# First stage of a graph network: one-hots in two large steps of each sort pass, normalise operations spread singly, statistics further ahead

### What is the reference?

```python
h = jnp.maximum(_layernorm(x, axis=-1), 0.0)        # x: 50000 x 128
xx = _resmlp(h, res_w1[0], ...)                     # every node
xs, xp, xd = (_resmlp(h, res_w1[i], ...)[idx_j] for i in (1, 2, 3))   # 12500 edges
s = xx + segment_sum(gs * xs, idx_i)
p = segment_sum(gp * xp[:, None, :], idx_i); d = segment_sum(gd * xd[:, None, :], idx_i)
pa, pb = split(dot(p, w_pp), 2); da, db = split(dot(d, w_pd), 2)
y = s + (pa * pb).sum(-2) + (da * db).sum(-2)
out = x + _resmlp(y, res_w1[4], ...)
# _resmlp(x) = dot(silu(x + dot(silu(dot(silu(x), w1) + b1), w2) + b2), wout)
# idx_i = src, idx_j = dst
```

### What does the change do?

A pass makes its one-hots in two block steps of 49 instead of seven of 14, and its chunks begin four block steps after its first one-hots instead of ten: at steps 4 and 53 instead of 10 and 60. In a step with one-hots, and the one after, ScalarE normalises all four tiles of a block; in others VectorE takes two. The 20 normalise operations of a batch of four blocks, in two steps before, are spread over four from the fifth batch on (the fourth over three), single operations between statistics, picks and one-hots. A block's statistics are taken nine steps ahead instead of seven. The ranks of a chunk are computed ahead of the reading of counts.

```diff
@@ -95,7 +95,7 @@
 
     NX = 14
     CH = 7
-    OH = 14
+    OH = 49
     T = -(-E // P)
     CHUNKS = T // CH
     assert CHUNKS * CH == T
@@ -270,7 +270,7 @@
             m = 0
             BANK_X = (psum[0], psum[1], psum[2], psum[6])
             BANK_A, BANK_COUNT, BANK_RUN, BANK_O = psum[3], psum[4], psum[5], psum[7]
-            passes = (Pass(0, 0, 8, 10, by_low), Pass(1, 50, 58, 60, by_src))
+            passes = (Pass(0, 0, 2, 4, by_low), Pass(1, 49, 51, 53, by_src))
             LN_OPS = 20
             batches = [(0, 2), (2, 2)] + [(b, min(4, NB - b)) for b in range(4, NB, 4)]
 
@@ -300,22 +300,19 @@
 
             def stats_at(k):
 
-                blocks = (2 * k + 2, 2 * k + 3) if k < 5 else (k + 7,)
+                early = ((2, 3), (4, 5, 6, 7), (8, 9), (10, 11), (12, 13), (14,), (15,))
+                blocks = early[k] if k < len(early) else (k + 9,)
                 return [b for b in blocks if b < NB]
 
-            def parts_at(k):
-
-
-                if k == 0:
-                    return [(1, p) for p in range(8)]
-                if k == 2:
-                    return [(2, p) for p in range(8)]
-                todo = []
-                for B in range(3, len(batches)):
-                    p = k - (batches[B][0] - 3)
-                    if p in (0, 1):
-                        todo += [(B, 4 * p + i) for i in range(4)]
-                return todo
+            def norm_steps_at(k):
+
+
+                for B, (b, n) in enumerate(batches):
+                    first, steps = ((0, 1), (0, 1), (1, 1), (3, 3))[B] if B < 4 else (b - 5, 4)
+                    if B and first <= k < first + steps:
+                        each = -(-LN_OPS // steps)
+                        return [(B, i) for i in range(1, LN_OPS + 1) if (i - 1) // each == k - first]
+                return []
 
             def by_scalar(b):
 
@@ -485,7 +482,7 @@
                         if hi == TB:
                             last.then_inc(st_done, 1)
 
-                    def ln_part(B, part):
+                    def norm_step(B, i):
 
 
                         b, n = batches[B]
@@ -494,57 +491,44 @@
                         t = [lnt[:, q, i, 0:w] for i in range(6)]
                         mean, r, nb = means[:, q, 0:w], rnorm[:, q, 0:w], nbias[:, q, 0:w]
                         V_ = nc.vector
-                        if part == 0:
...
-                        elif part == 7:
...
+                        needs = {4: 1, 5: 2, 6: 4, 7: 6, 8: 6, 9: 7, 10: 9}.get(i, i - 1 if i > 10 else 0)
+                        if needs:
+                            dve.wait_ge(ln_done, at0 + needs)
+                        if i == 1:
...
+                        elif i == 20:
...
                     def centre(b):
@@ -597,9 +581,11 @@
                         dve.wait_ge(s_digit, 3 * n + 3)
                         nc.vector.tensor_reduce(corr[:, :], equal[:, :, :, :].rearrange("p c j i -> p (c j) i"), AX.X, ALU.add).then_inc(s_corr, 1)
 
-                    def onehots(ps, k):
-                        for t in ps.made(k):
+                    def onehots(ps, k, between):
+                        for n, t in enumerate(ps.made(k)):
                             last = nc.vector.tensor_scalar(onehot[:, t, :], digits_h[:, :], digit_f[:, t:t + 1], None, ALU.is_equal)
+                            if n % 2:
+                                between()
                         last.then_inc(s_oh, 1)
 
                     def totals(ps):
@@ -610,7 +596,7 @@
                         dve.wait_ge(s_scan, 2 * ps.n + 2)
                         nc.vector.tensor_tensor(base[:, :], upto[:, :], total[:, :], ALU.subtract).then_inc(s_base, 1)
 
-                    def picks(ps, c, half):
+                    def picks(ps, c, half, between):
                         n = ps.n
                         dve.wait_ge(s_run, n * CHUNKS + c + 1)
                         for j in ((0, 1, 2, 3), (4, 5, 6))[half]:
@@ -643,41 +630,46 @@
                     nc.vector.tensor_scalar(before_h[:, :], column[:, 0:P], part[:, 0:1], None, ALU.is_gt).then_inc(s_dve, 1)
                     for b in (0, 1):
                         stats(b, 0, TB)
-                    for part_ in range(8):
-                        ln_part(0, part_)
+                    for i in range(1, LN_OPS + 1):
+                        norm_step(0, i)
                     digits(passes[0])
 
                     for k in range(NB):
-                        blocks, todo = stats_at(k), parts_at(k)
+                        blocks, todo, pick = stats_at(k), norm_steps_at(k), picks_at(k)
+
+                        def next_norm_step():
+
+                            if todo:
+                                norm_step(*todo.pop(0))
                         centre(k + 1)
-                        for b in blocks[:1]:
-                            stats(b, 0, TB)
-                        rectify(k + 1)
-                        for b in blocks[1:]:
-                            stats(b, 0, TB)
-                        for B, p in todo[:1]:
-                            ln_part(B, p)
-                        pick = picks_at(k)
+                        for b in blocks:
+                            for j in range(TB):
+                                stats(b, j, j + 1)
+                                if k >= 7:
+                                    next_norm_step()
+                            if b == blocks[0]:
+                                rectify(k + 1)
+                        if not blocks:
+                            rectify(k + 1)
                         if pick:
-                            picks(*pick)
-                        for B, p in todo[1:2]:
-                            ln_part(B, p)
+                            picks(*pick, next_norm_step)
                         for ps in passes:
                             if k == ps.onehots and ps.n:
                                 digits(ps)
                             if len(ps.made(k)):
-                                onehots(ps, k)
+                                onehots(ps, k, next_norm_step)
                             if k == ps.onehots + T // OH:
                                 corrections(ps)
+                        while todo:
+                            next_norm_step()
+                        if pick:
+                            ranks(*pick)
+                        for ps in passes:
                             if k == ps.bases:
                                 dve.wait_ge(s_count, ps.n + 1)
                                 nc.vector.tensor_copy(counts_h[:, :], BANK_COUNT[:, 0:LOW]).then_inc(s_counts, 1)
                             if k == ps.bases + 1:
                                 totals(ps)
-                        for B, p in todo[2:]:
-                            ln_part(B, p)
-                        if pick:
-                            ranks(*pick)
                         if k == 9:
                             for j in range(TB):
                                 nc.vector.tensor_scalar(trash_by_tile[:, j:j + 1], part[:, :], float(N + (1 + j) * P), None, ALU.add)
@@ -806,8 +798,6 @@
                                 if ps.n == 0 and g == 0:
                                     pe.wait_ge(s_dve, 2)
                                 counts(ps, g)
-                            if k == ps.bases:
-                                seeds(ps)
                         if 0 <= k - 2 < NB:
                             pe.wait_ge(s2_done, k - 1)
                             nc.tensor.matmul(BANK_X[(k - 2) % 4][:, :], w2_sb[:, m, :], s2[:, (k - 2) % 3, :], start=False, stop=True,
@@ -820,6 +810,9 @@
                                 last = nc.tensor.matmul(BANK_O[:, j * P:(j + 1) * P], s3[:, (k - 3) % 3, j * P:(j + 1) * P], wo_sb[:, m, :],
                                                         start=True, stop=True)
                             last.then_inc(o_done, 1)
+                        for ps in passes:
+                            if k == ps.bases:
+                                seeds(ps)
             return stored
 
         def rows_of(k):
```

More of the change, by code:

```diff
@@ L496, in ln_part @@
                         V_ = nc.vector
-                        def after(i):
-                            dve.wait_ge(ln_done, at0 + i)
-                        if part == 0:
+                        needs = {4: 1, 5: 2, 6: 4, 7: 6, 8: 6, 9: 7, 10: 9}.get(i, i - 1 if i > 10 else 0)
+                        if needs:
+                            dve.wait_ge(ln_done, at0 + needs)
+                        if i == 1:
                             dve.wait_ge(st_done, b + n)
                             V_.tensor_tensor(t[1], st[:, :, 1], st[:, :, 4], ALU.subtract).then_inc(ln_done, 1)
+                        elif i == 2:
@@ L503, in ln_part @@
                             V_.tensor_tensor(t[0], st[:, :, 1], st[:, :, 4], ALU.add).then_inc(ln_done, 1)
+                        elif i == 3:
```

(27 more changed lines are left out.)

### What does the profiler show before the change?

One profiled execution on the slowest core, in us unless ns is written; L12 is line 12 of the kernel. 1 busy time (PEld: TensorE's weight loads), 2 busy tenths in 40 slices (PEclk: granted clock), 3 DMA queues, 4 the chain that ended last, 5 costly groups with the idle time before them and its releaser, 6 DMA issues. The chain is left out here.

```text
span 1355.0 us, 23283 instructions
## 1 busy us (share of the span) xinstructions
PE 1161.4 (86%) x6835; PEld 783.0 (58%) x6835; DVE 674.1 (50%) x2446; ACT 771.2 (57%) x1445; POOL 459.1 (34%) x423
## 2 busy tenths in 40 slices
PE   4976668698668666499999999999993999999998
PEld 2654445476445444166666666666671666666665
DVE  9966456597446541155556655555562122222222
ACT  3855456587556445155555555555540666666665
POOL 3055444302454452415555655555442000000000
PEclk9988878799788778699999999999996999999999
DMA  7654435565445323113333333333332788888875
GB/s 223 213 185 153 143 125 182 197 202 193 142 136 185 118 94 112 36 19 56 55 55 54 47 55 53 53 55 55 65 61 58 235 261 257 257 256 259 261 255 204
DMA packets 162765, 190.56 MB, mean 141 GB/s; under 512 B 57956, under 2 KB 82444, under 8 KB 162413
## 3 DMA queue, kind: packets, MB, share of 16 engines
q1 hardware_dynamic: 124636, 144.39, 35.3%
q0 software_dynamic: 23920, 19.29, 8.7%
q10 hardware_dynamic: 14112, 25.70, 5.0%
HBM read 93.01 MB, written 96.30 MB: 140 GB/s over the span
## 5 line engine op out<-in xcount | busy, mean ns | idle before, releaser
L1140 POOL DMA_INDIRECT node_sums<-rowout,row_i x98 | 155.1, 1583 | 194.3 <-ACT rowout L1407 171.8
L896 DVE TENSOR_TENSOR rowout<-bank,xin 128x512 f32<-128x512 f32 x98 | 67.8, 692 | 248.1 <-PE bank L974 248.1
L820 PEld LDWEIGHTS bank<-wo_sb,s 128*128 128x128 f32 x784 | 111.6, 208 | 112.7 <-issue 112.6
L820 PE MATMUL bank<-wo_sb,s 128*128 128x128 f32 x784 | 115.1, 294 | 54.6 <-ACT rowout L752 36.5
L430 POOL DMA_INDIRECT edges_by_src<-pay,rank_i x98 | 97.6, 996 | 164.4 <-DVE rank_i L629 123.2
L430 POOL DMA_INDIRECT edges_by_low<-pay,rank_i x98 | 96.9, 989 | 129.0 <-DVE rank_i L629 102.2
L618 DVE SCALAR_TENSOR_TENSOR picked<-bank,onehot 128x256 bf16<-128x256 f32 x196 | 71.8, 420 | 135.7 <-PE bank L775 93.5
L974 PEld LDWEIGHTS bank<-wo_sb,s 128*128 128x128 f32 x784 | 102.8, 191 | 47.8 <-issue 47.8
L715 ACT ACTIVATE xn<-xin,nbias,rnorm 128x128 f32<-128x128 f32 x230 | 108.8, 489 | 16.6 <-DVE nbias L548 16.6
L1177 DVE SCALAR_TENSOR_TENSOR h<-bank,b_sb,hT 128x512 f32<-128x512 f32 (+1 forms) x75 | 55.5, 740 | 123.3 <-PE bank L1479 113.4
L72 POOL DMA_INDIRECT yin<-node_h,er x98 | 95.1, 970 | 61.5 <-issue 29.3
(11 more groups left out here) (198 smaller groups left out, 2387.4 us busy)
## 6 DMA issues: line engine op xcount, KB each, us to landing
xin<-in_x_dram SPq DMA_DIRECT2D x196, 256.0 KB, 3.5
node_h<-xn SPq DMA_DIRECT2D x98, 256.0 KB
node_sums<-rowout SPq DMA_DIRECT2D x98, 256.0 KB
yin<-node_sums SPq DMA_DIRECT2D x98, 256.0 KB, 3.8
out_dram<-rowout ACTq DMA_DIRECT2D x98, 256.0 KB, 3.6
border_sums_by_tile<-border_sums SPq DMA_DIRECT2D x24, 256.0 KB, 2.1
pay<-edges_by_low POOLq DMA_DIRECT2D x1, 2058.0 KB, 9.2
edges_by_low<-pay,rank_i POOLq DMA_INDIRECT x98
```

The costliest lines, as they stand in the source:

```text
L820: last = nc.tensor.matmul(BANK_O[:, j * P:(j + 1) * P], s3[:, (k - 3) % 3, j * P:(j + 1) * P], wo_sb[:, m, :], start=True, stop=True)
L896: nc.vector.tensor_tensor(rowout[:, q, :, :].rearrange("p t f -> p (t f)"), BANK_O[:, :], xin[:, q, :, :].rearrange("p t f -> p (t f)"), A ...
L1140: nc.gpsimd.indirect_dma_start(out=ysum, out_offset=bass.IndirectOffsetOnAxis(ap=row_i[:, t % 2, j:j + 1], axis=0), in_=urow[:, t % 2, j, ...
```

### What were the times without the change?

| | |
|---|---|
| Median of three runs | 1367.55 us |
| The profiled execution | 1356.79 us |
| Span of its profile | 1355.0 us |
| TensorE busy | 1161.4 us, 86% |
| VectorE busy | 674.1 us, 50% |
| ScalarE busy | 771.2 us, 57% |
| GpSimd busy | 459.1 us, 34% |

### Faster or slower?

The kernel now needs 2.0% more time.

The kernel after takes 1386.82 us (median of 10 runs, 1381.38 to 1392.88), the kernel before 1363.43 us beside it (10 runs): ratio 1.0196, 95% interval 1.0158 to 1.0233. By the medians that is 23 us slower. The ratio is formed from the fast runs alone, so it is not the quotient of these two medians, which is 1.0172. The ratio's interval lies on both sides of 1.02. The profiled execution took 1378.6 us.

The account below looks back on a forecast made before the run. The first stage (0 to 537 us) was taken as paced by VectorE during one-hots, with no engine full while ranks are scattered. Moved steps up to +20 us, 10 us given back: 1375 us, range 1345 to 1398.

Parts of the forecast that it names:

- within 2%: Whole kernel: measured time within 2% of the kernel before, chance 0.69.
- slower by over 2%: Whole kernel: time more than 2% above the kernel before, chance 0.20.
- The sum of moved steps: First stage: each pass's VectorE-bound stretch shortens some 10 us, six steps run elsewhere for 20 us; up to +20 us for both.
- the 10 us given back: First stage: single normalise steps fill gaps between dependent operations and ranks come more evenly, credited 10 us against the loss.
- The early scatter: First stage: starting the scatter six steps earlier ends nothing earlier, since the stage ends with its last block.
- The burst in TensorE: First stage: TensorE, queuing counts in order, sits through 49 one-hots (10 us) with little else to do.
- The way to the other side: Scatter steps paced by normalising bunched in VectorE: 0.5 us less for each of 68, with hidden one-hots, about 1335 us.

### Why was the prediction right in direction and too small?

The prediction said 1375 us, in a range from 1345 to 1398, some 8 us over the 1367.55 us then known; measured were 1386.82 us and 23 us over the kernel before. The time lies inside the range, and whether it is "within 2%" or "slower by over 2%" is not decided, since the ratio is 1.0158 to 1.0233. The direction and the main mechanism held; a term that was credited against it did not exist.

**The main cause.** The loss is chiefly the one-hots in two bursts of 49. Put alone into the kernel before they cost 1.46% (0.73 to 2.18), about 20 us; with the one-hots back at 14 a step and all else of the change kept, 0.74% was left of 1.96%. In the kernel before, VectorE's one-hots and the block steps on TensorE and ScalarE ran side by side: in 20 us of that stretch TensorE was busy all 20, VectorE 19.7 and ScalarE 16.6. With bursts ScalarE has 6.6 of 20. TensorE's program has the counts between a block step's matmuls: in pass two it waits 1.5 and 2.2 us for the two bursts and counts 49 for 5.5 and 7.2 us, so ScalarE waits 5.9 and 8.4 us for the matmuls behind, and VectorE then waits 3.5 us for the last counts. Twelve block steps that had gone along beside the one-hots were done elsewhere, where a step takes about 3 us and little is to spare: from 250 to 277 us TensorE is busy 26.3 and ScalarE 26.6 of 27 us.

The Trainium skill says in "PSUM — Partial Sum Buffer", section "Engine vs sequencer instructions", that matmuls start and complete in program order. The trace agrees: with the one-hots in bursts and the counts 14 to a step, TensorE sat 5.89 us before the first of them, and the block's matmuls behind stood with it.

**The sum of moved steps.** Predicted were 20 us off the one-hot stretches and up to 40 us for the twelve steps elsewhere, at 3.3 us each, so up to 20 us in all. The trace gave 20.4 us off, and 32.1 us for the steps elsewhere, 2.7 us each, so 11.7 us net; against a uniform 3.03 us a step the one-hots cost 16 us more than before (45.6 against 29.6), and the bursts alone took 20 us (interval 10 to 30). This term held in kind, and was sized generously for the trace. With 20 us and 10 us given back the prediction's terms make 1377.6 us; it said 1375.

**The step that failed** is the 10 us given back: that single normalise steps fill gaps between dependent operations, and ranks come more evenly. There is no such gain. With the rest of the change and the one-hots as before, the kernel was slower than before by 0.74% (0.43 to 1.05), about 10 us, so the credit of 10 us was a cost of 10 us. While ranks are scattered VectorE is busy little more than half the time, 27.75 of 50 us before and 26.70 after, so there was no full engine there to relieve. Statistics nine blocks ahead, tried alone, made no difference (0.9996, 0.9946 to 1.0045), so that cost comes with the spread normalising or the small reordering beside it. It seems to lie in the scatter stretches: brought to each kernel's median time, an estimate from eight traces, the two stretches together take 394 to 397 us in the three kernels without spread normalising and 403 to 407 us in the five with it. Which of the two edits it is, and in which wait, stays open.

**The early scatter.** It was said that starting it sooner ends nothing sooner. That held: with the bursts kept and the scatter put back to the steps of before, the time was 1387.62 us, the same as with the change.

**The burst in TensorE.** It was said that TensorE sits through 49 one-hots, 10 us, with little else to do; this entered the sum with no number. In pass one it came near, with waits of 8.8 and 5.0 us; in pass two TensorE waited only 1.5 and 2.2 us, and what held the blocks there was the run of 49 counts. Nor is it a matter of the place of the counts alone: with counts three steps later the blocks ran on (ScalarE 14.1 of 20 us under the one-hots) and the time went up by 15 us over the change; VectorE then waited 23.5 us for the counts, and TensorE 20.2 us for rows that VectorE had not yet normalised. With the one-hots in bursts and the counts 14 to a step the median was 7 us above the change, no gain. In these runs a burst on one engine was waited for either in front of it or behind it.

**The way to the other side**, scatter steps paced by normalising bunched in VectorE, was wrong: 34 scatter steps took 193.9 us in pass one, 194.8 before, and none were won in pass two.

### What carries over to other kernels?

Side work that runs on one engine beside a pipeline on others was cheaper here in pieces of 2.8 us, which fit into a pipeline step there of about 4.2 us (41.9/10), than in pieces of 9.8 us; sizes between were not tried. Gathered into bursts it takes the same engine time but most of the overlap is gone, and the pipeline's steps come up elsewhere at full price. Before compressing such work into fewer steps, count the steps that leave the stretch, at their free pace, against the time by which the stretch gets shorter. Give no credit for smoother work on an engine that is idle nearly half the time there.

### What was not expected of the hardware?

The 49 counts in one run of matmuls took 5.52 us in one burst and 7.19 us in the next, 113 and 147 ns each. The first ran with the granted clock at 1.00 throughout. In the second, part of the counts ran at the lower of the two levels (1.2 and 2.4 GHz), as line 754 alone shows (us, counts, granted clock):

```profile
300.00:302.00 2.00, 2.00 (x11) 1.45 (x10) 0.50 0.11 35
...
304.00:306.00 2.00, 2.00 (x20) 1.63 (x17) 1.00 0.00 0
```

So 2 us held 11 counts at 0.50 and 20 at 1.00, and the same burst cost 1.7 us more in the second step than in the first. TensorE had waited 2.23 us before the second burst and 1.53 us before the first; what in this brought the clock down is not shown.
